# Three LayerNorm applies of an attention phase, on ScalarE in place of VectorE

**Trace summary.** How to read it: one execution, slowest core, us unless ns; L and a number is a source line. 1 busy time by engine, 2 the same in 40 slices (tenths; PEclk the granted TensorE clock), 3 DMA queues, 4 the chain that set the end, 5 groups by cost and what they waited for, 6 DMA issues and landing times. The chain is left out here.

```text
span 2556.3 us, 45958 instructions
## 1 busy us (share of the span) xinstructions
PE 2283.0 (89%) x13826; PEld 1924.5 (75%) x13827; DVE 1777.2 (70%) x3905; ACT 1339.9 (52%) x3357; POOL 938.2 (37%) x856
## 2 busy tenths in 40 slices
PE   5989889989989988988898958789989999899997
PEld 4777777777777777777777847678878888787775
DVE  6888888888888888888889836533334444377666
ACT  4766666666666666666666623333345555423332
POOL 3444343344334334344334410366500000166563
PEclk9999999999999999999999978899999999999999
DMA  8200101010010010010100002444323333444452
GB/s 283 99 17 17 33 16 33 16 33 16 16 33 16 16 33 16 16 33 16 30 19 25 18 30 97 144 161 140 124 85 103 103 103 103 140 129 158 158 168 93
DMA packets 158371, 184.47 MB, mean 72 GB/s; under 512 B 14193, under 2 KB 143730, under 8 KB 158322
## 3 DMA queue, kind: packets, MB, share of 16 engines
q1 hardware_dynamic: 143730, 141.87, 17.4%
q0 software_dynamic: 14592, 41.96, 5.1%
HBM read 98.32 MB, written 85.46 MB: 72 GB/s over the span
## 5 line engine op out<-in xcount | busy, mean ns | idle before, releaser
L826 POOL TENSOR_TENSOR roped<-rope_c,rope_s 128x512 f32<-128x512 f32 x192 | 249.6, 1300 | 482.6 <-DVE rope_s L623 481.6
L944 PE MATMUL sh_h_ps<-sh_xT,shared_w_split 128*128 128x512 f32 x1536 | 384.0, 401 | 7.3 <-DVE sh_xT L1002 7.2
L831 POOL TENSOR_TENSOR kq<-roped,kq 128x512 fp32r<-128x512 f32 x192 | 248.5, 1294 | 284.7 <-ACT kq L454 284.7
L944 PEld LDWEIGHTS sh_h_ps<-sh_xT,shared_w_split 128*128 128x128 f32 x1536 | 288.3, 193 | 69.8 <-issue 7.4
L470 ACT ACTIVATE probs<-probs,row_inv 128x512 f32<-128x512 f32 (+3 forms) x512 | 266.8, 559 | 134.1 <-DVE row_inv L590 133.9
L305 PE MATMUL s_ps<-kq 128*128 128x512 f32 (+3 forms) x1536 | 326.2, 335 | 10.3 <-POOL kq L831 9.4
L332 PEld LDWEIGHTS o_ps<-pT,v_split 128*128 128x128 f32 x1536 | 240.3, 191 | 86.0 <-DVE pT L576 22.6
L332 PE MATMUL o_ps<-pT,v_split 128*128 128x512 f32 (+3 forms) x1536 | 275.0, 329 | 29.3 <-DVE oT L576 15.3
L461 ACT ACTIVATE probs<-s_ps,neg_max 128x512 f32<-128x512 f32 (+3 forms) x512 | 266.8, 527 | 58.6 <-DVE neg_max L582 56.5
L576 DVE TENSOR_TENSOR pT<-t_ps,pT 128x512 fp32r<-128x512 f32 (+3 forms) x512 | 231.1, 482 | 82.2 <-ACT pT L454 80.6
L454 ACT ACTIVATE pT<-t_ps 128x512 fp32r<-128x512 f32 (+3 forms) x512 | 202.3, 436 | 152.2 <-PE t_ps L318 126.1
(11 more groups left out here) (150 smaller groups left out, 4071.5 us busy)
## 6 DMA issues: line engine op xcount, KB each, us to landing
expert_rows<-filler SPq DMA_DIRECT2D x136, 128.0 KB, 1.8
e_x<-expert_rows SPq DMA_DIRECT2D x136, 128.0 KB, 2.0
expert_results<-e_y SPq DMA_DIRECT2D x136, 128.0 KB, 1.7
x_in<-_attn_hidden_states_dram SPq DMA_DIRECT2D x16, 512.0 KB, 4.1
x_res<-_attn_hidden_states_dram SPq DMA_DIRECT2D x16, 512.0 KB, 4.6
x<-yn SPq DMA_DIRECT2D x16, 512.0 KB, 3.2
xn<-wkv_in SPq DMA_DIRECT2D x16, 512.0 KB, 3.2
sh_x_in<-xn SPq DMA_DIRECT2D x16, 512.0 KB, 4.9
```

The source lines that it names most:

```text
L826: pool.tensor_tensor(roped[:, r, :], rope_c[:, r, :], rope_s[:, r, :], ALU.add).then_inc(rope_sum, 1)
L831: pool.tensor_tensor(kq[:, parity, j, LO, :], roped[:, r, :], kq[:, parity, j, HI, :].bitcast(F32), ALU.subtract).then_inc(kq_lo, 1)
L944: mm = pe.matmul(bank[:], w[:, a, k, m * P:(m + 1) * P], xT[:, c, k, :], start=(n == 0), stop=(n == 3 * KC - 1))
```

**Starting point.**

| | before |
|---|---|
| time, median of 3 runs | 2563.39 us (2562.56 to 2563.97) |
| span of the profiled execution | 2556.3 us |
| TensorE matmul busy (PE) | 2283.0 us, 89% |
| VectorE busy (DVE) | 1777.2 us, 70% |
| ScalarE busy (ACT) | 1339.9 us, 52% |
| GpSimd busy (POOL) | 938.2 us, 37% |
| mean granted TensorE clock | 0.977 |
| from 60 to 1400 us: PE, DVE, ACT, POOL busy | 1213.96, 1140.23, 857.34, 537.15 us of 1340 |

**Reference program.**

```python
def _layernorm(x, axis=-1, eps=1e-05):
    m = jnp.mean(x, axis=axis, keepdims=True)
    v = jnp.var(x, axis=axis, keepdims=True)
    return (x - m) / jnp.sqrt(v + eps)
...
x = x + _layernorm(_L0_attn_ref(_layernorm(x, axis=-1), Wq, Wk, Wv, Wo), axis=-1)
x = x + _layernorm(_L0_ffn_ref(_layernorm(x, axis=-1), ...), axis=-1)
```

**Modification.** The applies go from VectorE's queue to ScalarE's, as `Identity` activations with a scale and a bias for each row: (x - mean) * rstd becomes x * rstd + shift, with shift = -mean * rstd. GpSimd works out shift in two more small instructions for each LayerNorm. In ScalarE's queue xn and xn2 stand in two halves of two tiles, yn in one piece, at other places than before. The statistics stay on VectorE.

```diff
@@ scalar
+            def normalised(out, in_, scale, shift_, i):
+                return act.activation(out, in_, ACT.Identity, bias=shift_[:, i:i + 1], scale=scale[:, i:i + 1])
+            def ln_apply(b_next, tiles):
+                act.wait_ge(ln_rstd, b_next + 1)
+                for i in tiles:
+                    ap = normalised(xn[:, i, :], x_in[:, i, :], rstd, shift, i)
+                if NT - 1 in tiles:
+                    ap.then_inc(xn_ready, 1)
...
                     kq_next(0)
+                    if p == 3 and not first:
+                        x2_apply(b - 1, (0, 1))
                     normalise(b, p, 1)
                     exponentials(b, p, 2)
+                    if p == 3 and not first:
+                        x2_apply(b - 1, (2, 3))
+                    if p == 1 and not first:
+                        y_apply(b - 1)
                     pT_high(b, p, 0)
...
                     exponentials(b, p, 3)
+                    if p == 1 and not last:
+                        ln_apply(b + 1, (0, 1))
                     normalise(b, p, 3)
...
                     normalise(b, p, 4)
-
+                    if p == 1 and not last:
+                        ln_apply(b + 1, (2, 3))
@@ vector
-            def ln_apply(b_next):
-                dve.wait_ge(ln_rstd, b_next + 1)
-                for i in range(NT):
-                    ap = dve.tensor_scalar(xn[:, i, :], x_in[:, i, :], mv[:, i, 0:1], rstd[:, i:i + 1],
-                                           ALU.subtract, ALU.mult)
-                ap.then_inc(xn_ready, 1)
...
                     rotate_next(1, rotate_sin)
-                    if p == 1 and not first:
-                        y_apply(b - 1)
...
-                    if p == 3 and not first:
-                        x2_apply(b - 1)
                     inverse(b, p, 2)
...
                     v_next(3)
-                    if p == 1 and not last:
-                        ln_apply(b + 1)
@@ gpsimd, inverse_std
                 pool.wait_ge(mv_ready, count)
-                pool.tensor_tensor(vare_[:], mv_[:, :, 1], eps_t[:], ALU.add).then_inc(vare_ready, 1)
-                pool.wait_ge(vare_ready, count)
-                pool.tensor_tensor(rstd_[:], vare_[:], mhalf_t[:], ALU.pow).then_inc(rstd_ready, 1)
+                pool.tensor_tensor(vare_[:], mv_[:, :, 1], eps_t[:], ALU.add).then_inc(step_ready, 1)
+                pool.tensor_tensor(shift_[:], mv_[:, :, 0], minus_t[:], ALU.mult).then_inc(step_ready, 1)
+                pool.wait_ge(step_ready, count * 3 - 1)
+                pool.tensor_tensor(rstd_[:], vare_[:], mhalf_t[:], ALU.pow).then_inc(step_ready, 1)
+                pool.wait_ge(step_ready, count * 3)
+                pool.tensor_tensor(shift_[:], shift_[:], rstd_[:], ALU.mult).then_inc(rstd_ready, 1)
```

More of the change, by code:

```diff
@@ L102, in attention_phase @@
         mhalf_t = sb("mhalf_t", [P, NT])
+        minus_t = sb("minus_t", [P, NT])
         ident = mask_in[:, 0, :]
@@ L117, in attention_phase @@
         x2_vare = sb("x2_vare", [P, NT])
+        x2_shift = sb("x2_shift", [P, NT])
         xnT = sb("xnT", [P, 2, KC, T], F32R)
@@ L122, in attention_phase @@
         vare = sb("vare", [P, NT])
+        shift = sb("shift", [P, NT])
         y_stats = sb("y_stats", [P, NT, 6])
@@ L126, in attention_phase @@
         y_vare = sb("y_vare", [P, NT])
+        y_shift = sb("y_shift", [P, NT])
         rope_c = sb("rope_c", [P, 2, T])
@@ L208, in batches, with y_of @@
             slot_work(B - 1, False, True)
+        def y_of(i):
+            return y_ps[i // 2][:, (i % 2) * C:(i % 2 + 1) * C]
         def ring_base(b):
@@ L503, in v_high, with y_apply, x2_apply @@
                 high_part(v_s[:, HI, i, :], ring[(RING_START + RING_V + i) % 2][:]).then_inc(v_hi, 1)
+            def normalised(out, in_, scale, shift_, i):
[6 more added lines that the diff above has]
+                    ap.then_inc(xn_ready, 1)
+            def y_apply(b):
+                act.wait_ge(y_rs, b + 1)
+                wait_if_any(act, x1_stored, b * 16)
+                for i in range(NT):
+                    ap = normalised(yn[:, i, :], y_of(i), y_rstd, y_shift, i)
+                ap.then_inc(yn_ready, 1)
+            def x2_apply(b, tiles):
+                act.wait_ge(x2_rs, b + 1)
+                wait_if_any(act, xn2_stored, b * 16)
+                for i in tiles:
+                    ap = normalised(xn2_sb[:, i, :], yn[:, i, :], x2_rstd, x2_shift, i)
+                if NT - 1 in tiles:
+                    ap.then_inc(xn2_ready, 1)
             def xT_high(b_next, unit, k, bank):
@@ L553, in work @@
                     normalise(b, p, 4)
+                    if p == 1 and not last:
+                        ln_apply(b + 1, (2, 3))
+            ln_apply(0, range(NT))
             for k in range(KC):
@@ L571, in _ @@
                 oT_high(B - 1, NP - 1, h)
+            y_apply(B - 1)
+            x2_apply(B - 1, range(NT))
         @block.vector
@@ L647, in ln_statistics @@
                 ag.then_inc(ln_mv, 1)
-            def ln_apply(b_next):
-                dve.wait_ge(ln_rstd, b_next + 1)
-                for i in range(NT):
-                    ap = dve.tensor_scalar(xn[:, i, :], x_in[:, i, :], mv[:, i, 0:1], rstd[:, i:i + 1],
-                                           ALU.subtract, ALU.mult)
-                ap.then_inc(xn_ready, 1)
-            def y_of(i):
-                return y_ps[i // 2][:, (i % 2) * C:(i % 2 + 1) * C]
             def y_statistics(b):
@@ L668, in y_statistics @@
                 ag.then_inc(y_mvs, 1)
[L670 to L677, removed]
             def x2_statistics(b):
@@ L688, in x2_statistics @@
                 ag.then_inc(x2_mvs, 1)
[L690 to L697, removed]
             def copy_xn2T(unit0, bank0):
@@ L778, in _ @@
             ln_statistics(0)
-            ln_apply(0)
             for k in range(KC):
@@ L803, in _ @@
             y_statistics(B - 1)
-            y_apply(B - 1)
             x2_statistics(B - 1)
-            x2_apply(B - 1)
             end = ring_base(B - 1) + RING_ROUTER_END
@@ L812, in _, with inverse_std @@
         def _(pool):
-            def inverse_std(count, mv_, vare_, rstd_, mv_ready, vare_ready, rstd_ready):
+            def inverse_std(count, mv_, vare_, rstd_, shift_, mv_ready, step_ready, rstd_ready):
                 pool.wait_ge(mv_ready, count)
-                pool.tensor_tensor(vare_[:], mv_[:, :, 1], eps_t[:], ALU.add).then_inc(vare_ready, 1)
-                pool.wait_ge(vare_ready, count)
-                pool.tensor_tensor(rstd_[:], vare_[:], mhalf_t[:], ALU.pow).then_inc(rstd_ready, 1)
+                pool.tensor_tensor(vare_[:], mv_[:, :, 1], eps_t[:], ALU.add).then_inc(step_ready, 1)
[4 more added lines that the diff above has]
+                pool.tensor_tensor(shift_[:], shift_[:], rstd_[:], ALU.mult).then_inc(rstd_ready, 1)
             def add_products(pair, j, parity, unit):
@@ L850, in work @@
                     if p == 1 and not first:
-                        inverse_std(b, y_mv, y_vare, y_rstd, y_mvs, y_ve, y_rs)
+                        inverse_std(b, y_mv, y_vare, y_rstd, y_shift, y_mvs, y_ve, y_rs)
                     pair_next(range(2))
                     if p == 0 and not last:
-                        inverse_std(b + 2, mv, vare, rstd, ln_mv, ln_vare, ln_rstd)
+                        inverse_std(b + 2, mv, vare, rstd, shift, ln_mv, ln_vare, ln_rstd)
                     if p == 2 and not first:
-                        inverse_std(b, x2_mv, x2_vare, x2_rstd, x2_mvs, x2_ve, x2_rs)
+                        inverse_std(b, x2_mv, x2_vare, x2_rstd, x2_shift, x2_mvs, x2_ve, x2_rs)
                     pair_next(range(2, 3))
@@ L862, in _ @@
             pool.memset(eps_t[:], EPS)
+            pool.memset(minus_t[:], -1.0)
             pool.memset(mhalf_t[:], -0.5).then_inc(pool_consts, 1)
             pool.wait_ge(pool_consts, 1)
-            inverse_std(1, mv, vare, rstd, ln_mv, ln_vare, ln_rstd)
+            inverse_std(1, mv, vare, rstd, shift, ln_mv, ln_vare, ln_rstd)
             pair_work(0, 0, KC)
             batches(pool, work)
-            inverse_std(B, y_mv, y_vare, y_rstd, y_mvs, y_ve, y_rs)
+            inverse_std(B, y_mv, y_vare, y_rstd, y_shift, y_mvs, y_ve, y_rs)
             add_residual(B - 1)
-            inverse_std(B, x2_mv, x2_vare, x2_rstd, x2_mvs, x2_ve, x2_rs)
+            inverse_std(B, x2_mv, x2_vare, x2_rstd, x2_shift, x2_mvs, x2_ve, x2_rs)
 def shared_ffn(nc, ctx, name, xn2, shared_out, w1_s, w2_s, w3_s, ident, first_block, blocks):
```

**After the run.** The kernel now needs 1.6% less time.

| | before | after |
|---|---|---|
| time, median of 4 runs | 2563.29 us (2562.56 to 2563.97) | 2521.22 us (2516.6 to 2526.8) |
| ratio, 95% interval | | 0.9839 [0.9827, 0.9852] |
| span of the profiled execution | 2556.3 us | 2520.6 us |
| mean granted TensorE clock, profiled execution | 0.977 | 0.976 |
| VectorE busy | 1777.2 us | 1639.8 us |

The attention phase is 36.5 us shorter and the rest of the program is as long as it was. The profiled execution after took 2522.28 us, 1.7 us over its span; by the same step the profiled one of before took about 2558 us, some 5 us less than its timed runs.

A forecast was written before the change was run, and what follows sets the result against it. TensorE was taken as the attention phase's busy engine, with VectorE setting its remaining waits. From 2563.4 us, less 28 us net gain over 14 batches, plus 3 us at the ends, it predicted 2538 us, between 2512 and 2568.

The forecast's parts named there:

- TensorE is the busy engine, VectorE sets the waits left in it: Attention phase: over 1390 us TensorE's transposes waited 77.7 us, in 57 waits, for VectorE's low part of pT.
- At most 4.5 us a batch is given back, 2.77 us behind xn and 1.74 us behind xn2: TensorE's idle times behind the xn and xn2 applies bound the gain at about 4.5 us a batch; yn has none.
- Of ScalarE's 6.2 us a batch, 2.5 us come back as waits: ScalarE's twelve added activations, 0.516 us each, take 6.2 us a batch; 2.5 us of it was estimated to return as TensorE waits.
- 2 us a batch over 14 batches, 28 us: Net gain in the attention phase, after ScalarE's returned waits: 2 us a batch, about 28 us over 14 batches.
- 3 us lost at the two ends of the phase: Where nothing overlaps, slower applies and one more GpSimd step were to cost about 3 us.
- The strongest way to slower, ScalarE's additions wholly on the chain: All 6.2 us on the scores-to-pT chain against 4.5 us returned: 1.7 us a batch lost, 2590 us; slower had chance 0.18.

**Why the forecast came out right.**

The main cause of the 42 us is that two of the three moved applies, xn (for the next batch) and xn2 (behind the residual), could not run on VectorE beside GpSimd. As float32 tensor_scalars from SBUF to SBUF they stood still until GpSimd's instruction ended, 4.4 us instead of 1.6 us at xn, and what stood behind them in VectorE's queue, a row maximum and a low part of pT (VectorE's half of the transposed probabilities, which TensorE's next transposes wait for), came late to TensorE: it waited 2.77 us there in each batch, and 1.74 us behind xn2. With four tensor_scalars whose results nothing uses put back in each of those two places, the changed kernel took 2569.71 us, the level of before; with bn_stats of the same undisturbed length in the same places it took 2522.78 us. With the xn apply alone moved it took 2532.09 us, most of the gain.

- *TensorE is the busy engine, VectorE sets the waits left in it.* Right: of the waits for the low part of pT, 39.6 us went (77.7 to 38.1 us), the other waits stayed, and the attention phase is 36.5 us shorter.
- *At most 4.5 us a batch is given back, 2.77 us behind xn and 1.74 us behind xn2.* Right: both waits went. The 0.72 us and 0.16 us that stand there now belong to the next step. The step took the lengths of the applies as they stood; that a plain apply takes 1.6 us and GpSimd makes it 4.4 us was in the spread of its durations (median 408, longest 2448 ns) and was not read. It did not change the forecast, because the change removed the whole apply. It would have changed a forecast that left the work on VectorE. How fast the kernel is with xn and xn2 on VectorE in a form that isn't stretched, no run shows.
- *Of ScalarE's 6.2 us a batch, 2.5 us come back as waits.* The length was right: 6.3 us by the groups' busy time, though ScalarE's busy time as a whole rose by 4.6 us only. The share on the chain was the term that was mis-sized: 1.65 us. The second half of xn, 1.09 us ahead of a high part of pT, costs 0.72 us, yn 0.77 us (a wait of 0.15 us became 0.92 us), and xn2 0.16 us at most. The first half of xn costs nothing, as forecast; the two halves of xn2 were forecast to cost as well and cost next to nothing. With yn put back on VectorE a batch took 88.73 us against 89.50 us, and the kernel 2513.32 us.
- *2 us a batch over 14 batches, 28 us.* Measured 2.74 us (92.24 to 89.50 us), 38 us; the waits above, 4.51 less 1.65 us, give 2.86 us. So it is the share on the chain that made the forecast too small.
- *3 us lost at the two ends of the phase.* Right: the first transposes of xn start at 10.4 us instead of 9.46 us, and from the last low part of oT to the last logits it takes 23.0 us instead of 21.4 us, 2.6 us in sum. So 38 - 2.6 is 36 us, which the traces show; the forecast sum was 25 us, and the measured time lies 17 us below the likeliest one.
- *The strongest way to slower, ScalarE's additions wholly on the chain.* It happened in part, 1.65 of 6.3 us. ScalarE had been idle behind VectorE, so most of the additions had somewhere to go.

About 6 of the 42 us are not in the difference of the two traces, whose spans differ by 35.7 us. Before, the timed runs took some 5 us longer than the profiled one would by its span, with lower mean clocks (0.969 to 0.975 in 13 later runs of the kernel before, 0.977 in the profile); which batches lost it in those runs is not recorded.

**What to carry to other kernels.**

Where an instruction's mean is far above its median (here 1160 against 408 ns), look at what the other engines do in the long ones before pricing a move: here the cost was not the work, it was VectorE's tensor_scalar standing still beside GpSimd. Moving such an operation to ScalarE paid here because ScalarE idled behind VectorE; an operation that was never stretched (yn, out of PSUM) had nothing to give back and cost 0.77 us a batch. Judge each part of a bundled change by the wait behind its own place.

**What the runs showed of the hardware.**

A long wait can cost twice. In the changed kernel with tensor_scalars put back into the two old places, TensorE's clock in the profile fell to half, 1.2 GHz, in 11 of the 14 batches in which it waits 2.76 or 2.77 us behind VectorE's stretched instructions, each time about the end of that wait. In one of them its granted clock was, by stretches of two us (busy time of PE, PEld, DVE, ACT, POOL, then PEclk, DMA share, GB/s):

```profile
1106.00:1108.00 2.00, 1.08 (x5) 1.11 (x6) 2.00 (x6) 0.78 (x2) 0.00 (x0) 0.73 0.78 246
1108.00:1110.00 2.00, 2.00 (x7) 1.51 (x6) 1.28 (x4) 1.94 (x5) 0.00 (x0) 0.50 0.98 266
1110.00:1112.00 2.00, 2.00 (x12) 1.77 (x11) 1.65 (x4) 0.00 (x0) 0.92 (x1) 0.91 0.04 12
```

and its timeline:

```profile
1101.41 1.64 PE L286 MATMUL ring<-xnT,wk_split 128*128 128x512 f32 x6
...
1106.92 1.08 PE L326 MATMUL t_ps<-mask_in,probs 128*128 128x128 f32 x4 [2.76 <-DVE pT L625]
1107.65 2.87 PE L286 MATMUL ring<-xnT,wq_split 128*128 128x512 f32 x6
```

After the wait six matmuls take 2.87 us, where the six ahead of it took 1.64 us. The DMA traffic of that stretch alone doesn't explain it: in the next batch it is as dense behind the same wait (a share of 0.92 from 1201.40 to 1203.40 us), and the clock stays at 1.00. A batch with such a fall took 93.3 to 94.5 us, one without it 92.2 us. From 60 to 1440 us the mean granted clock of this kernel was 0.98, and 1.00 in the kernel with the bn_stats and in the change. The kernel's ten runs show how much that is: those with a mean clock of 0.976 or 0.977 took 2558 to 2562 us, those at 0.963 to 0.969 took 2571 to 2585 us, the two between them 2566 and 2568 us. In the kernel before, the profile shows such a fall at 2 of 14 waits of the same place and length, one of them that which ends at 719.57 us (granted clock 0.50 from 722 to 724 us), and these two batches took 93.5 us instead of 92.3 us. In the four other profiles no such wait between 60 and 1420 us is longer than 1.74 us, and the clock does not fall there. So part of what long waits cost appears as slower matmuls, not as waits, and differs from run to run.
